# The order of attention's last steps, and the last sequence's tiles of tokens taken one by one

## The edit

In attention, VectorE normalises pairs 0 and 1 beside the last unit's copies of probabilities, and TensorE transposes those pairs ahead of the last unit's probabilities; the last unit's values go to bank 7 in place of bank 6, so that their product doesn't wait for the copy of the unit before; two banks are assigned anew. The expert layer's statistics wait for each tile's sum instead of attention's end waiting for both. For the last sequence, VectorE takes two of the last delta unit's four sums of squares, its gated heads are transposed into two banks and copied in two halves, the sum of tile 0 goes ahead of the last gating, and the layer norm before the last block is done tile by tile, tile 0 before tile 1's sum. The stand-in matmuls there are 4 and 13 and 1 in place of 7, 3, 12 and 3. The result is added and stored tile by tile, in two transfers.

```diff
--- before.py
+++ after.py
@@ -348,9 +348,11 @@
         pe.matmul(bank, ones_and_zeros[:, 0:P], spread(ones_and_zeros, 1, 2), start=True, stop=True)
 
 
-def norm_stats(dve, x, w, stats, aggr, var_ready):
+def norm_stats(dve, x, w, stats, aggr, var_ready, x_done=None):
 
     for t in range(NT):
+        if x_done:
+            dve.wait_ge(*x_done(t))
         dve.bn_stats(w["bn6"][:, t, :], x[:, t, :]).then_inc(stats, 1)
     for t in range(NT):
         dve.wait_ge(stats, t + 1)
@@ -579,8 +581,9 @@
     k_pairs = split.k_flat.rearrange("p (t g n) -> p t g n", t=NT, n=P)
     key_size = NKV * 2 * SEQ // 2
     outT = ar.tensor[:, Q_TERMS_AT:Q_TERMS_AT + NKV * SEQ].rearrange("p (u n) -> p u n", n=SEQ)
-    out_bank = [banks[0], banks[1], banks[2], banks[3]]
-    head_bank, wo_bank = [banks[5], banks[2]], [banks[0], banks[1]]
+    out_bank = [banks[0], banks[2], banks[1], banks[3]]
+    head_bank, wo_bank = [banks[4], banks[5]], [banks[0], banks[2]]
+    value_bank = lambda u: banks[7] if u == NKV - 1 else banks[6]
     keys = C["keys"][:, 0:key_size].bitcast(BF16).rearrange("p (g e n) -> p g e n", e=2, n=SEQ)
     qT = C["keys"][:, key_size:].bitcast(BF16).rearrange("p (a n) -> p a n", n=SEQ)
     v32, mask = C["v32"], C["causal_bf"]
@@ -678,7 +681,10 @@
         def weigh_values(u):
             pe.wait_ge(probsT_dve, 2 * (u + 1))
             pe.wait_ge(probsT_act, u + 1)
-            if u:
+            if u == units - 1:
+
+                pe.wait_ge(pair_exp, GROUPS * units)
+            elif u:
 
                 pe.wait_ge(outT_ready, u)
             else:
@@ -686,17 +692,18 @@
                 pe.wait_ge(qT_dve, 2)
             for j in range(GROUPS):
                 rows = slice(32 * j, 32 * j + 32)
-                pe.matmul(banks[6][rows, 0:SEQ], v32[:, 0, u, :],
+                pe.matmul(value_bank(u)[rows, 0:SEQ], v32[:, 0, u, :],
                           probsT[u % 2][:, j, 0:2, :].rearrange("p b n -> p (b n)"), start=True, stop=False,
                           skip_group_check=True)
-                mm = pe.matmul(banks[6][rows, P:SEQ], v32[:, 1, u, :],
+                mm = pe.matmul(value_bank(u)[rows, P:SEQ], v32[:, 1, u, :],
                                probsT[u % 2][:, j, 2, :], start=False, stop=True, skip_group_check=True)
             mm.then_inc(pv_mm, 1)
 
         def transpose_out(pair):
             pe.wait_ge(outT_ready, 2 * pair + 2)
             pe.wait_ge(first_exp, GROUPS * units)
-            pe.wait_ge(pair_exp, GROUPS * units)
+
+            pe.wait_ge(pair_exp, GROUPS * units if pair >= 2 else 2 * (2 * units - 2))
             for t in range(NT):
                 for i in range(2):
                     at = (2 * t + i) * P
@@ -738,13 +745,14 @@
                 weigh_values(u - 2)
             if u + 1 < units:
                 score_pair(u + 1, 0)
+        transpose_out(0)
+        transpose_out(1)
         transpose_probs(units - 1)
         weigh_values(units - 2)
-        for pair in range(units // 2 - 1):
-            transpose_out(pair)
         weigh_values(units - 1)
         transpose_heads(0)
-        transpose_out(units // 2 - 1)
+        transpose_out(2)
+        transpose_out(3)
         project_heads(0)
         transpose_heads(1)
         project_heads(1)
@@ -831,7 +839,7 @@
 
         def copy_out(u):
             dve.wait_ge(pv_mm, u + 1)
-            dve.tensor_copy(outT[:, u, :], banks[6][:, 0:SEQ]).then_inc(outT_ready, 1)
+            dve.tensor_copy(outT[:, u, :], value_bank(u)[:, 0:SEQ]).then_inc(outT_ready, 1)
 
         def copy_probs(u, m):
             dve.wait_ge(probsT_mm, 3 * u + m + 1)
@@ -865,8 +873,12 @@
         for u in range(1, units + 1):
             if u < units:
                 pair_maxima(u, 1)
+            if u == units:
+                normalise(0)
             for m in range(2):
                 copy_probs(u - 1, m)
+            if u == units:
+                normalise(1)
             if u + 1 < units:
                 first_maxima(u + 1)
             if u >= 2:
@@ -874,17 +886,16 @@
             if u + 1 < units:
                 pair_maxima(u + 1, 0)
         copy_out(units - 1)
-        for pair in range(units // 2):
-            normalise(pair)
+        normalise(2)
+        normalise(3)
         for t in range(NT):
             dve.wait_ge(wo_mm, t + 1)
             dve.tensor_tensor(x[:, t, :], x[:, t, :], wo_bank[t][:, 0:D], ALU.add).then_inc(x_done, 1)
-        dve.wait_ge(x_done, NT)
-
-    return pv_mm
-
-
...
 
 
 
@@ -1013,7 +1024,7 @@
 
     @block.vector
     def _(dve):
-        norm_stats(dve, x, w, stats, aggr, var_ready)
+        norm_stats(dve, x, w, stats, aggr, var_ready, lambda t: (x_done, t + 1))
         norm_apply_beside_gpsimd(dve, x, w, rstd_ready, xn_ready)
 
         dve.wait_ge(xnT_ready, 1)
@@ -1080,7 +1091,51 @@
         dve.wait_ge(x_added, NT * n_exp)
 
 
...
+class FinalNorm:
+
+
+    def __init__(self, ar, sem, x):
+        self.x, self.arena = x, Arena(ar.tensor, WORK)
+        self.w = norm_buffers(self.arena)
+        self.moments, self.var_ready = sem("moments"), sem("var_ready")
+        self.rstd_ready, self.xn_ready = sem("rstd_ready"), sem("xn_ready")
+        self.xnT_psum, self.xnT_ready = sem("xnT_psum"), sem("xnT_ready")
+
+    def stats(self, dve, t):
+        w = self.w
+        dve.bn_stats(w["bn6"][:, t, :], self.x[:, t, :]).then_inc(self.moments, 1)
+        dve.wait_ge(self.moments, 2 * t + 1)
+        dve.bn_aggr(w["mean_var"][:, t, :], w["bn6"][:, t, :]).then_inc(self.moments, 1)
+        dve.wait_ge(self.moments, 2 * t + 2)
+        dve.tensor_scalar(w["var_eps"][:, t:t + 1], w["mean_var"][:, t, 1:2], LN_EPS, None,
+                          ALU.add).then_inc(self.var_ready, 1)
+
+    def rstd(self, pool, C, t):
+        pool.wait_ge(self.var_ready, t + 1)
+        pool.tensor_tensor(self.w["rstd"][:, t:t + 1], self.w["var_eps"][:, t:t + 1], C["neg_half"][:, 0:1],
+                           ALU.pow).then_inc(self.rstd_ready, 1)
+
+    def rows(self, dve, t):
+        w = self.w
+        dve.wait_ge(self.rstd_ready, t + 1)
+        dve.tensor_scalar(w["xn"][:, t, :], self.x[:, t, :], w["mean_var"][:, t, 0:1], w["rstd"][:, t:t + 1],
+                          ALU.subtract, ALU.mult).then_inc(self.xn_ready, 1)
+
+    def transposes(self, pe, C, bank, t):
+        pe.wait_ge(self.xn_ready, t + 1)
+        for k in range(KD):
+            mm = pe.transpose(bank[:, k * P:(k + 1) * P], self.w["xn"][:, t, k * P:(k + 1) * P],
+                              C["ident"])
+        mm.then_inc(self.xnT_psum, 1)
+
+    def copy(self, act, bank, t):
+        tokens = slice(t * P, (t + 1) * P)
+        act.wait_ge(self.xnT_psum, t + 1)
+        act.activation(self.w["xnT"][:, :, tokens], bank[:, 0:KD * P].rearrange("p (k n) -> p k n", k=KD),
+                       ACT.Copy).then_inc(self.xnT_ready, 1)
+
+
...
 
 
 
...
     if has_prev:
         prev_stats, prev_aggr, prev_var_ready, prev_rstd_ready = (
             sem("prev_stats"), sem("prev_aggr"), sem("prev_var_ready"), sem("prev_rstd_ready"))
@@ -1528,13 +1585,18 @@
         def transpose_gated(n):
             for r in range(DREP):
                 pe.wait_ge(gated_ready, DREP * n + r + 1)
-                mm = pe.transpose(banks[6][:, r * P:(r + 1) * P], o_gated[n % 2][:, r, :], C["ident"])
+                bank = banks[7] if final and n == len(units) - 1 and r >= DREP // 2 else banks[6]
+                mm = pe.transpose(bank[:, r * P:(r + 1) * P], o_gated[n % 2][:, r, :], C["ident"])
+                if final and n == len(units) - 1 and r == DREP // 2 - 1:
+                    mm.then_inc(gatedT_mm, 1)
             mm.then_inc(gatedT_mm, 1)
 
         def project_output(n):
             g, c = units[n]
             pe.wait_ge(gatedT_ready, n + 1)
             for r in range(DREP):
+                if final and n == len(units) - 1 and r == DREP // 2:
+                    pe.wait_ge(gatedT_ready, n + 2)
                 mm = pe.matmul(banks[4][:, 0:D], o_gatedT[:, r, :], C["o_w"][:, DREP * g + r, :],
                                start=(r == 0), stop=(r == DREP - 1))
             mm.then_inc(y_mm, 1)
@@ -1621,10 +1683,11 @@
                 project_output(n - 1)
         last = len(units) - 1
         pe.wait_ge(gatedT_ready, last)
-        keep_busy(pe, C, banks[5], 7)
+        keep_busy(pe, C, banks[5], 4 if final else 7)
         transpose_gated(last)
         pe.wait_ge(x_added, last)
-        keep_busy(pe, C, banks[5], 3)
+        if not final:
+            keep_busy(pe, C, banks[5], 3)
         project_output(last)
 
     @block.scalar
@@ -1789,7 +1852,7 @@
                 act.wait_ge(state_mm, g + 1)
                 act.activation(flat(state), banks[4], ACT.Copy).then_inc(state_ready, 1)
             act.wait_ge(o_ready, n + 1)
-            for r in range(DREP):
+            for r in range(DREP // 2 if final and f == len(units) else DREP):
                 act.wait_ge(sum_q_ready, DREP * min(f + 1, len(units)))
```

(107 more changed lines are left out.)

## The program it belongs to

```python
x = x + _L0_attn_ref(_layernorm(x), wq, wk, wv, wo)      # 32 heads of 8, 8 key heads, causal softmax
x = x + _L0_ffn_ref(_layernorm(x), ...)                  # router, 8 experts (top 2) and a shared one
x = x + _L1_attn_ref(_layernorm(x), ...)                 # gated delta rule, 16 heads of 128
x = x + _L1_ffn_ref(_layernorm(x), lut, gate_idx, up_idx, down_idx)
```

```python
o = o * rsqrt(mean(o * o, axis=-1) + EPS) * out_norm_w
o = o * silu(g)
return o.reshape(B, S, H * DV) @ o_w.T
...
h = silu(x @ lut[gate_idx].T) * (x @ lut[up_idx].T)      # 688 wide
return h @ lut[down_idx].T
```

## Where the time went without the edit

| | |
|---|---|
| time, median of 3 runs | 559.32 us (557.55 to 560.32) |
| the profiled execution: its own time, its span | 557.55 us, 555.8 us |
| spans of the cores | 550.2 to 555.8 us |
| busy share of the span, PE / DVE / ACT / POOL | 85% / 74% / 57% / 21% |
| mean granted TensorE clock, slowest core | 0.971 of full speed |

### Its profile

The page is one execution under the profiler, slowest core; times in us unless marked ns, Lnnn a source line. Parts: engine busy times, 40 slices in busy tenths (PEclk is TensorE's granted clock), DMA queues, the critical chain, the costliest instruction groups (busy, mean ns, idle before and its releaser), DMA issues. The chain is left out here.

```text
span 555.8 us, 11183 instructions; the slowest of 8 cores (550.2 to 555.8 us)
## 1 busy us (share of the span) xinstructions
PE 473.1 (85%) x3856; PEld 345.3 (62%) x3856; DVE 412.2 (74%) x1198; ACT 318.4 (57%) x953; POOL 115.5 (21%) x127
## 2 busy tenths in 40 slices
PE   2866897989766998998978979987799999998897
PEld 1545575785541567777656758855585567767665
DVE  3974894686689887988768957966798688896521
ACT  0421994575781568686358945457723568785421
POOL 3000203360210024232400034512100122243100
PEclk9888998999988999999998999999899999999999
DMA  6883889000020300000000000000202100000000
GB/s 170 200 183 72 234 257 300 16 2 0 7 47 0 78 0 1 21 1 2 2 1 1 2 2 1 2 1 5 48 1 56 41 2 1 2 2 2 1 0 19
DMA packets 29895, 24.77 MB, mean 45 GB/s; under 512 B 17616, under 2 KB 28048, under 8 KB 29072
## 3 DMA queue, kind: packets, MB, share of 16 engines
q1 hardware_dynamic: 27216, 21.98, 15.2%
q10 hardware_dynamic: 2624, 2.08, 1.3%
HBM read 20.53 MB, written 2.82 MB: 42 GB/s over the span
## 5 line engine op out<-in xcount | busy, mean ns | idle before, releaser
L549 POOL TENSOR_TENSOR rounded_work<-gate_up,rounded_work 128x512 fp32r<-128x512 f32 x18 | 23.1, 1286 | 83.4 <-ACT rounded_work L534 83.4
L1307 POOL TENSOR_TENSOR work<-work,neg_half 128x4 f32<-128x4 f32 x16 | 16.5, 1031 | 112.0 <-DVE work L2063 112.0
L1973 DVE TENSOR_TENSOR work<-work 128x110 f32<-128x110 f32 (+20 forms) x236 | 38.5, 245 | 0.1
L1412 PE MATMUL bank<-g_w,work 128*128 128x512 f32 x56 | 29.3, 663 | 9.6 <-DVE work L1973 6.2
L348 PE MATMUL bank<-ident 128*128 128x512 bf16 x151 | 36.9, 380 | 0.0
L1821 DVE SCALAR_TENSOR_TENSOR work<-bank,conv_w,work 128x253 f32<-128x253 f32 (+2 forms) x72 | 29.3, 476 | 6.0 <-ACT work L1638 6.0
L268 PE MATMUL bank<-lut_one_hot,lut_diag 128*32 128x344 bf16 (+1 forms) x648 | 25.9, 320 | 8.6 <-DVE lut_one_hot L293 5.6
L1538 PE MATMUL bank<-o_w,work 128*128 128x256 f32 x128 | 30.5, 381 | 0.8 <-ACT work L1761 0.8
L1821 DVE SCALAR_TENSOR_TENSOR work<-psum_scores,conv_w,work 128x253 f32<-128x253 f32 (+2 forms) x72 | 29.1, 474 | 2.5 <-ACT work L1638 2.4
L1276 POOL TENSOR_TENSOR work<-work 128x512 f32<-128x512 f32 x16 | 21.5, 1342 | 41.7 <-ACT work L1681 41.7
L268 PEld LDWEIGHTS bank<-lut_one_hot,lut_diag 128*32 128x32 bf16 x648 | 19.9, 105 | 14.8 <-issue 10.4
(11 more groups left out here) (284 smaller groups left out, 1286.2 us busy)
## 6 DMA issues: line engine op xcount, KB each, us to landing
qkv_w<-in_qkv_wT SPq DMA_DIRECT2D x1, 3072.0 KB, 23.4
gate_up<-in_gate_up SPq DMA_DIRECT2D x1, 2304.0 KB, 12.2
lut_index_bf<-scratch_index SPq DMA_DIRECT2D x12, 172.0 KB, 5.3
g_w<-in_g_wT SPq DMA_DIRECT2D x1, 2048.0 KB, 26.3
o_w<-in_o_wT SPq DMA_DIRECT2D x1, 2048.0 KB, 15.4
lut_index_bf<-scratch_index SPq DMA_DIRECT2D x12, 128.0 KB, 4.8
down<-in_down SPq DMA_DIRECT2D x1, 1152.0 KB, 17.3
work<-scratch_kk SPq DMA_DIRECT2D x8, 128.0 KB, 2.7
```

Of the source, the lines that this page charges most:

```text
L549: pool.tensor_tensor(self.up_lo[n % RING], self.up_source(n), self.up_hi[n % RING].bitcast(F32), ALU.subtract).then_inc(self.up_lo_ready, 1)
L1412: mm = pe.matmul(gate_bank[n], w["xnT"][:, k, chunk(c)], C["g_w"][:, k, g * 512:(g + 1) * 512], start=(k == 0), stop=(k == KD - 1))
L1973: dve.tensor_tensor(out, a, b, op).then_inc(inv_part[part], 1)
```

## Forecast, written ahead of the run

It took two chains of short steps on the path, with no engine full, to be the bound: 559.3 less 4.0 (attention's end, twice) less 2.4 (the program's end) gives 552.9 us, range 550.3 to 556.2 us.

## Timing with the edit

The edit saved 1.5% of the run time.

| | before | after |
|---|---|---|
| time, median of 4 runs each, us | 558.43 | 550.70 |
| ratio after / before, 95% interval | | 0.9845 (0.9804 to 0.9887) |
| spans of the cores, us | 550.2 to 555.8 | 540.2 to 548.9 |
| busy, PE / DVE / ACT, us | 473.1 / 412.2 / 318.4 | 471.9 / 413.3 / 318.2 |
| stand-in matmuls (PE L348) | 151, 36.9 us | 144, 35.3 us |

The median after counts one execution of 583.72 us, in which the four cores of one die had a granted clock of 0.85; the ratio is that of the fast executions alone, after 550.61, 548.86, 550.79 and a fifth one of 549.12 us. By it the kernel became faster by 1.55%, which is 8.7 us of 558.43 (6.3 to 10.9). No engine does less work worth naming: busy time moved by a microsecond or so. So the gain should be in waits.

The account below looks back on a forecast made before the run.

Parts of the forecast that it names:

- Both places are on the path: Attention's end and the program's end: chains of short steps, no engine full, each engine's later work queued behind them.
- Attention, 2.0 us each: Attention's end, once per sequence: last normalisation near 328.4 in place of 330.4, 2.0 us, twice, 4.0 us.
- The last delta unit, 1.4 us: Program's end: squares shared, copy in halves; the sum at 531.00 comes near 529.6, 1.4 us less.
- The last layer norm, 0.6 us: Last delta sum to last block's first matmul, 4.55 us: 0.6 us less, 13 stand-in matmuls probably setting the end.
- The last sum and the store in halves, 0.4 us: Program's end: the last add and the store in halves give 0.4 us.
- Little should be given back: Behind attention: little of the gain lost, because the expert and delta layers start when attention ends.
- The way to a slower kernel, the clock at half over the last block: Last block, matmuls busy 16.84 us: clock halved, about 569.7 us in all; slower by over 0.5% had chance 0.03.

Follow-up runs that it names:

- attention's part alone: Only attention's end changed (order, bank 7, the expert statistics' wait) against the kernel before, the program's end left as before: 553.13 us against 559.93, ratio 0.9907.
- the end's part alone: Only the program's end changed (squares shared, heads in halves, layer norm, last sum and store by tile) against the kernel before: 557.02 us against 559.93, ratio 0.9951.

## Looking back

### Why the prediction was right in direction and too small

**What was measured, and its cause.** The kernel became 8.7 us faster (ratio 0.9845, 0.9804 to 0.9887), because two chains of short steps on the path became shorter. Attention's end, run once for each of two sequences, went from 13.74 us (14.16 in the mean for the first) to 11.29 us each, and the program's end, behind the last delta unit's output, from 33.0 to 30.0 us. With attention's part alone the kernel was 5.2 us faster (3.3 to 7.2), with the end's part alone 2.7 us (0.6 to 4.9). In full clock the chains explain 2 x 2.44 + 2.99 = 7.9 us. The spans of the profiled executions became 7.6 us shorter in the mean of the cores: these 7.9, and 0.4 from attention's first end (below), less 1.0 us that the second delta layer took longer, and -1.2 and +0.8 us in two long stretches that differ by more than that from core to core in either kernel. The 8.7 us of the times agree with this within their interval (6.3 to 10.9).

**"Both places are on the path": right.** Each engine's later work queues behind them, and the 2.44 us were found again in the expert layer, whose router matmuls begin 16.71 us behind the last attention unit's maxima in place of 19.15 on every core. The wait for each tile's sum brought nothing on top: the layer's statistics start 2.77 us earlier, but its transposes stand behind 17 stand-in matmuls (3.83 us; nobody reads their result) and start 2.44 us earlier. After the change tile 0's rows are ready at about 329.9 us and the transposes start at 330.63, so fewer stand-ins there may be worth up to 0.7 us per sequence; that is an estimate from these rows, and was not run.

**The prediction's time.** It forecast 6.4 us less, from 559.3 to 552.9 us, with a range from 550.3. The median of all runs was 550.7 us, and the ratio taken from the 558.43 us of before gives 549.8 us, just below the range; 0.9 us of the distance is the lower median of before. The steps that failed are sizes: three terms of the gain each came out larger than forecast, and the loss that was put at nearly nothing came out at 1.0 us.

- *Attention, 2.0 us each: mis-sized, measured 2.44 (2.87 in the mean for the first, by the clock, below).* The prediction had the eight early transposes delay the last probabilities by 0.4 us; it was 0.20, since they took 0.93 us from their start to that of the next transposes, and the gap hid 0.73 of it. It put the last values' copy 1.0 us earlier; it came 1.31 us earlier. Undoing parts shows what is in it. With the new order but the last values in the old bank the end took 11.78 us. With the new bank, but pairs 0 and 1 transposed behind the last values and all four pairs normalised behind their copy, it took 12.88 us. With the whole change it took 11.29 us. The prediction named the bank and gave it no price; it is worth 0.49 us on top of the new order.
- *The last delta unit, 1.4 us: right, measured 1.39.* The squares shared between two engines brought their step 0.92 us forward (0.8 forecast), and the sum of tile 0 ahead of the gating took part of it back: with all squares on ScalarE the stretch was 0.71 us longer, not 0.92. The other 0.68 us, put down to the copy and projection in halves, are what is left over, and were not tested by themselves.
- *The last layer norm, 0.6 us: mis-sized, measured 0.87.* The prediction had the 13 stand-in matmuls probably set its end. They do: tile 1's transposes start 0.46 us behind its rows. But with 9 in place of 13 the stretch became shorter by only 0.35 us of their 0.9, since the chain of tile 1 on VectorE and GpSimd then sets it. The size of the gain was off, not what sets it.
- *The last sum and the store in halves, 0.4 us: mis-sized, measured 0.73,* of which 0.43 before the last sum's start (tile 0's sum no longer waits for tile 1's matmuls) and 0.30 behind it.

**"Little should be given back": wrong in part.** The second delta layer took 191.70 us in the mean in place of 190.67. It does the same work. On the slowest core, the time at half clock in its idle stretches rose from 6.8 to 10.2 us. That the clock is the cause is shown first by one kernel (the whole change, but the last values still in bank 6), in which three cores kept the full clock through a stretch where five lost it, and took 189.1 against 191.8 us and more. It holds in all eight profiled kernels, which do the same work in this layer up to its last unit. On 52 of their 64 cores the clock record of the layer has only two levels, full and half:

| time at half clock in the layer, us | cores | the layer took, us |
|---|---|---|
| 0 | 1 | 188.3 |
| 3.4 | 4 | 189.0 to 189.1 |
| 6.8 | 13 | 190.1 to 190.5 |
| 10.2 | 34 | 191.0 to 192.0 |

The other 12 cores had stretches at 0.81 of the clock besides. What attention's change does is move cores between these rows. With attention as before, in two kernels, 7 of 16 cores spent 10.2 us at half clock; with the whole of attention's change, in four kernels, 27 of 32 did. With attention's part alone it was all eight, at 191.8 us. But with bank 7 kept and pairs 0 and 1 moved behind the last values it was two of eight, and the layer took 190.0 us, less than before. So a shorter attention doesn't bring the loss by itself. Each kernel was profiled in one execution, and why the idle stretches lose the clock more often at the one place than at the other stays open.

**What the prediction didn't see.** Before, the clock fell to half around attention's first end on three of eight cores, which then took 14.7 to 15.1 us in place of 13.7, the slowest core among them. It did so on four of eight cores with the end's part alone, and on none of the 48 cores profiled with attention's change or a part of it. In the second sequence TensorE is busy 10.5 of the new end's 11.3 us against 10.8 of 13.7 before; that the less idle end keeps the clock is argued from this, not tested. It saved 0.4 us more in the mean, and 1.1 us more on the slowest core.

**The way to a slower kernel, the clock at half over the last block: didn't happen.** In the profiled execution the block ran at full clock in 15.94 us on all eight cores. As the Trainium skill's page "TensorE: Matmul & The Clock Gate", section "What's actually happening", puts it, the array's clock is gated by how busy it has lately been; the traces agree where the second delta layer idles (3.43 us busy of 6 us goes with a granted clock of 0.70, though not window by window, as 2.96 us busy two windows later goes with 1.00), and the new end of the program has no such gap (busy 3.42 of 3.68 us ahead of the last block).

**The range** leaned on the sum alone. The 95% interval of the ratio is over 2 us to either side, and the span of the same program differs between cores by up to 9 us; a lower end near 549 was warranted. The three mis-sized terms and the clock at attention's first end make 1.9 us more gain than forecast, of which the longer delta layer took back 1.0 us by luck. The mean span's 7.6 us, taken from the 558.43 us of before, would give 550.8 us, just inside the range; that the time fell just below it is within the noise.

### What to carry to other kernels

Where stages meet, look for work that is already complete and still queued ahead of, or behind, the last unit's step: pulling two pairs' transposes and normalisations into the wait before cost 0.20 us there and took 1.6 us off each attention's end. Count the stand-in matmuls too when the work around them gets shorter: 17 of them swallowed the 0.33 us that the earlier statistics had won. Give the last unit its own bank when reordering puts something ahead of the copy that frees the shared one. When an engine's loop is split between two (the squares), count what else the freed time was hiding: 0.92 us forward became 0.71 us of gain.

### What the runs showed of the hardware

- The same program takes one of a few durations in the same layer on different cores: 189.1 or 191.8 to 192.0 us, depending on whether the granted clock fell to half in one of its idle stretches (3.4 us at half clock against 10.2). The page "TensorE: Matmul & The Clock Gate" of the Trainium skill, section "HAM oscillation — how this bites in real kernels", describes kernels whose bursts between waits lose the clock again and again; here it happens at a few such places in a kernel whose TensorE is busy 86% of the span.
- A granted clock of 0.81 came in stretches with TensorE busy throughout (4.90 of 4.90 us), and made the last block 0.65 to 0.83 us longer where it fell. It came to pairs of cores (0 and 1, 2 and 3, 4 and 5, 6 and 7), with each stretch equally long on both, from 3.9 to 15.2 us: in the kernel after, cores 4 and 5 had it twice (7.3 and 6.5 us), 6 and 7 once (7.5 us), the other four never. The same page, section "Seeing it yourself", tells of a limiter at 13/16 of the clock for a whole die once three of its cores are in dense matmuls; the number agrees (0.81), but not the extent, as with 9 stand-in matmuls in place of 13 ahead of the last block only cores 2 and 3 of their die show it in that block, and here the traces decide.
- In the trace of the kernel after, two stores of 128 KB landed in 1.8 us each where one of 256 KB took 2.3 us, by the profile's DMA issues. So halving the store took 0.5 us off the last landing's length, and the stretch from the last sum's start to the end became 0.30 us shorter.
